# A state-space block with a quantised FFN on one core: Exp bounded on ScalarE, the state turned by blocks and transfers and added by GpSimd, and a new order on every engine

## The edit

Four things. (1) Softplus: Relu on ScalarE forms r = max(0, 17 - u) from PSUM, Exp forms exp(17 - r) = exp(min(u, 17)), Ln follows on the same engine; the cap on VectorE is gone. (2) For all items but the last two, `mix` no longer transposes `s_buf` on TensorE. VectorE turns it in 32x32 blocks into `gate`, sixteen transfers from SyncE's queue move the blocks into `s_tok`, and GpSimd adds `s_tok` to `x1` in the step after; the statistics of `x1` wait for that. (3) The order within a step is new on all five engines. (4) Some waits move with their buffers (`ssm_out`, `silu_gate`, `z_hi_of`, `delta_of`, `hidden_state`). The first FFN buffer is now `s_tok`, so its load comes after the last addition.

The diff, with unchanged lines left out, as are the declarations of the new semaphores and `SP_BOUND = 17.0` in place of `EXP_CAP`:

```diff
@@ -85,6 +85,7 @@
         cd_b = sb("cd_b", [P, CD])
+        sp_b = sb("sp_b", [P, HD + 1])
         g_row = sb("g_row", [P, D])
@@ -124,6 +125,9 @@
         z_lo = sb("z_lo", [P, CD, L], F32R)
+        s_blk = gate[:, :, :].rearrange("p c l -> p (c l)")
+        s_tok_row = sb("s_tok", [P, TT * XW])
+        s_tok = s_tok_row[:, 0:TT * D].rearrange("p (j f) -> p j f", j=4)
         x1 = sb("x1", [P, 2, TT, XW])
@@ -153,8 +157,7 @@
-        x1_extra = sb("x1_extra", [P, TT * XW])
-        x1_in = [rows(x1_extra[:, :]), rows(xn_row[:, :])]
+        x1_in = [rows(s_tok_row[:, :]), rows(xn_row[:, :])]
         x1_in += [rows(temps[:, k * TT * XW:(k + 1) * TT * XW]) for k in range(4)]
@@ -238,6 +242,10 @@
             return isinstance(n, int) and n == B - 1
+
+        def by_blocks(n):
+
+            return not (isinstance(n, int) and (n < 0 or n >= B - 2))
@@ -300,6 +308,17 @@
                 sp.dma_start(x_in[32 * g:32 * g + 32, 0, :, :], x_plain[0, 32 * g:32 * g + 32]).then_inc(d_x[0], 16)
+            def move_s(n):
+
+                if not by_blocks(n):
+                    return
+                sp.wait_ge(v_sT, n + 1)
+                wait(sp, g_x1s, CD * n)
+                groups = s_blk.rearrange("p (g f) -> p g f", g=4)
+                for g in range(4):
+                    for j in range(4):
+                        sp.dma_start(s_tok[32 * g:32 * g + 32, j, :], groups[32 * j:32 * j + 32, g, :]).then_inc(d_sT, 16)
+
             w_dram = {"w1": w1T, "dl": dlT, "A": AT, "B": BT, "C": CT, "D": DT, "w2": w2T, "w3": w3T}
@@ -338,19 +357,21 @@
                 load_residual(t - 2)
-                store_x1(t - 3, 1 - u)
                 if not absent(t + 1) and not (isinstance(t, int) and t == -1):
                     move_x(t + 1, 1 - u)
+                store_x1(t - 3, 1 - u)
                 if not absent(t + 3):
                     load_x(t + 3, 1 - u)
+                move_s(t - 2)
...
                 if last(t):
-                    load_x1(0)
                     sp.wait_ge(v_xnlo, CD * B)
                     load_x1(1)
+                    sp.wait_ge(g_x1s, CD * (B - 2))
+                    load_x1(0)
@@ -395,7 +416,7 @@
                         pe.wait_ge(v_init, 2)
-                if k == 0 and j == 0:
+                if j == 0:
                     pe.wait_ge(v_xslo, CD * n + CD)
@@ -465,18 +486,18 @@
                     return
-                if half == 0:
-                    pe.wait_ge(a_s, CD * n + CD)
                 if absent(n + 2):
...
-                for e in range(2):
-                    for k in range(CD):
-                        pe.matmul(mb[:, half, e * D + k * P:e * D + (k + 1) * P],
-                                  s_buf[:, k, (2 * half + e) * P:(2 * half + e + 1) * P], ident[:, :],
-                                  is_transpose=True, start=(e == 0 and k == 0), stop=True, skip_group_check=True)
+                if not by_blocks(n):
+                    pe.wait_ge(a_s, CD * n + CD)
+                    for e in range(2):
+                        for k in range(CD):
+                            pe.matmul(mb[:, half, e * D + k * P:e * D + (k + 1) * P],
+                                      s_buf[:, k, (2 * half + e) * P:(2 * half + e + 1) * P], ident[:, :],
+                                      is_transpose=True, start=(e == 0 and k == 0), stop=True, skip_group_check=True)
                 for k in range(CD):
@@ -484,8 +505,9 @@
                         tok = slice((2 * half + e) * P, (2 * half + e + 1) * P)
-                        for z, w in ((z_hi, w_hi), (z_hi, w_lo), (z_lo, w_hi)):
-                            done = pe.matmul(acc, z[:, k, tok], w["w3"][:, k, :], start=False, stop=True,
+                        for q, (z, w) in enumerate(((z_hi, w_hi), (z_hi, w_lo), (z_lo, w_hi))):
+                            done = pe.matmul(acc, z[:, k, tok], w["w3"][:, k, :],
+                                             start=by_blocks(n) and k == 0 and e == 0 and q == 0, stop=True,
                                              skip_group_check=True)
@@ -494,33 +516,30 @@
                 transpose_x(t, 0)
+                transpose_x(t, 1)
                 hidden_product(t - 1, 1 - u, 1, DL)
+                skip_product(t - 2, u, 0)
+                skip_product(t - 2, u, 1)
                 hidden_product(t - 1, 1 - u, 1, A)
-                hidden_product(t - 1, 1 - u, 0, B_)
-                transpose_x(t, 1)
-                skip_product(t - 2, u, 0)
-                if absent(t - 1):
-                    skip_product(t - 2, u, 1)
                 state_product(t - 2, u, 0)
-                if not absent(t - 1):
-                    skip_product(t - 2, u, 1)
                 hidden_product(t - 1, 1 - u, 2, DL)
...
                 hidden_product(t - 1, 1 - u, 3, DL)
+                hidden_product(t - 1, 1 - u, 0, B_)
                 hidden_product(t - 1, 1 - u, 2, A)
...
                 gate_product(t - 2, 0)
+                hidden_product(t - 1, 1 - u, 1, B_)
                 gate_product(t - 2, 1)
-                hidden_product(t - 1, 1 - u, 1, B_)
                 front_product(t, 0)
...
                 hidden_product(t - 1, 1 - u, 2, B_)
+                mix(t - 2, 0)
                 hidden_product(t - 1, 1 - u, 3, B_)
-                mix(t - 2, 0)
                 mix(t - 2, 1)
@@ -586,19 +605,29 @@
+            def below_bound(n, j):
+
+                if absent(n):
+                    return
+                if first(n):
+                    act.wait_ge(v_wlo, 2)
+                    act.wait_ge(v_spb, 2)
+                act.wait_ge(p_dl, HD * n + j + 1)
+                act.activation(softp[:, j % 2, :], hb[:, 3 * (j % 2), :], ACT.Relu, scale=-1.0,
+                               bias=sp_b[:, j:j + 1]).then_inc(a_relu, 1)
+
             def exp_u(n, j):
...
                     return
-                if isinstance(n, int) and n == 0:
-                    act.wait_ge(v_wlo, 2)
-                act.wait_ge(p_dl, HD * n + j + 1)
-                act.activation(softp[:, j % 2, :], hb[:, 3 * (j % 2), :], ACT.Exp, bias=col("dl_b", j)).then_inc(a_exp, 1)
+                act.wait_ge(a_relu, HD * n + j + 1)
+                act.activation(softp[:, j % 2, :], softp[:, j % 2, :], ACT.Exp, scale=-1.0,
+                               bias=sp_b[:, HD:HD + 1]).then_inc(a_exp, 1)
...
                     return
-                act.wait_ge(v_cap, HD * n + j + 1)
+                act.wait_ge(a_exp, HD * n + j + 1)
                 act.activation(softp[:, j % 2, :], softp[:, j % 2, :], ACT.Ln, bias=1.0).then_inc(a_ln, 1)
@@ -666,7 +695,12 @@
                 act.wait_ge(p_ssm, CD * n + m + 1)
-                wait(act, p_mix, 2 * n)
+                if hi:
+                    wait(act, p_gate, CD * n)
+                elif by_blocks(n - 1):
+                    wait(act, v_sT, n)
+                else:
+                    wait(act, p_mix, 2 * n)
                 out_, done = (s_hi, a_shi) if hi else (s_buf, a_s)
@@ -674,12 +708,15 @@
                 act.wait_ge(p_gate, CD * n + m + 1)
+                if by_blocks(n - 1):
+                    wait(act, d_sT, 2 * P * n)
                 act.activation(gate[:, m, :], mb[:, m, :], ACT.Silu).then_inc(a_gate, 1)
...
                 act.wait_ge(v_z, CD * n + m + 1)
+                wait(act, p_mix, 2 * n)
                 act.activation(z_hi[:, m, :], z_buf[:, m, :], ACT.Copy).then_inc(a_zhi, 1)
@@ -734,55 +771,61 @@
             def step(t, u):
+                below_bound(t - 1, 0)
                 exp_u(t - 1, 0)
+                ln_1p(t - 1, 0)
                 xn_hi_of(t, u, 0)
-                ln_1p(t - 1, 0)
+                hidden_hi(t - 2, u, 3)
+                below_bound(t - 1, 1)
                 exp_u(t - 1, 1)
-                hidden_hi(t - 2, u, 3)
+                ln_1p(t - 1, 1)
                 xn_hi_of(t, u, 1)
...
                     split_hi_of("B")
-                ln_1p(t - 1, 1)
+                    normalise_x(1, 1)
+                ssm_out(t - 2, 0, False)
+                below_bound(t - 1, 2)
                 ssm_out(t - 2, 0, True)
-                ssm_out(t - 2, 0, False)
-                normalise_x(t + 1, 1 - u)
                 if last(t - 1):
...
                     normalise(1)
+                exp_u(t - 1, 2)
+                ln_1p(t - 1, 2)
                 decay(t - 1, 0)
-                exp_u(t - 1, 2)
+                ssm_out(t - 2, 1, True)
                 ssm_out(t - 2, 1, False)
-                ssm_out(t - 2, 1, True)
+                below_bound(t - 1, 3)
                 exp_u(t - 1, 3)
                 decay(t - 1, 1)
-                ln_1p(t - 1, 2)
                 ln_1p(t - 1, 3)
...
                 silu_gate(t - 2, 0)
+                if not first(t):
+                    normalise_x(t + 1, 1 - u)
                 silu_gate(t - 2, 1)
...
                 centre_tap(t, 0)
+                centre_tap(t, 1)
                 z_hi_of(t - 2, 1)
-                centre_tap(t, 1)
```

(119 more changed lines are left out.)

## The program it belongs to

```python
def lin(x, w, b=0): return einsum('bld,od->blo', x, w) + b
def ssm(x):                              # x: layernormed input
    x = silu(depthwise_conv3(lin(x, w1)) + conv_b)
    x_delta = softplus(lin(x, dl_w, dl_b))
    A_bar = exp(-x_delta * lin(x, A_w, A_b))
    h = cumsum(lin(x, B_w, B_b) * cumprod(A_bar, axis=1), axis=1)
    s = lin(h, C_w, C_b) + lin(x, D_w, D_b)
    z = s * silu(lin(s, w2))
    return s + lin(z, w3)
def ffn(x):                              # x: layernormed
    xn = layernorm(x, 1e-3) * ln_gamma + ln_beta
    w_q, beta = ternary(weight)          # gamma: one maximum over the whole batch
    gamma = max(abs(xn))
    return clip(xn * 128 / gamma) @ w_q * (gamma * beta / 128)
x = x + ssm(layernorm(x))
x = x + ffn(layernorm(x))
```

## The kernel as it stood

| what | before |
|---|---|
| time, median of 3 | 1299.88 us (1299.14 to 1300.19) |
| profiled execution, its span | 1298.69 us, 1296.9 us |
| VectorE busy | 1254.2 us, 97% |
| TensorE busy | 1215.7 us, 94% |
| ScalarE busy | 937.3 us, 72% |
| GpSimd busy | 540.6 us, 42% |
| VectorE, each of 128x512: scan | 1.20 to 1.30 us |
| scalar_tensor_tensor from PSUM | 0.74 us |
| tensor_tensor | 0.66 to 0.68 us |
| statistics of an item (4 x 0.40 us) | 1.38 us |
| ScalarE activation 128x512 | 0.62 to 0.68 us |
| window 200 to 1000 us: VectorE, TensorE, ScalarE, GpSimd busy | 800.0, 795.2, 588.8, 332.1 us |

### Its profile

How to read it: one execution, slowest core, us unless ns; L and a number is a source line. 1 busy time by engine, 2 the same in 40 slices (tenths; PEclk the granted TensorE clock), 3 DMA queues, 4 the chain that set the end, 5 groups by cost and what they waited for, 6 DMA issues and landing times. The chain is left out here.

```text
span 1296.9 us, 20059 instructions
## 1 busy us (share of the span) xinstructions
PE 1215.7 (94%) x6029; PEld 1012.5 (78%) x6029; DVE 1254.2 (97%) x2031; ACT 937.3 (72%) x1560; POOL 540.6 (42%) x520
## 2 busy tenths in 40 slices
PE   3899999999999999999999999999999999967776
PEld 2688888888888888888888888888888888757775
DVE  6989999999999999999999999999999999979998
ACT  5667777777777777777777777777777776657884
POOL 1234434434443444334433434444444433326666
PEclk8899999999999999999999999999999999988999
DMA  6212122222212222212112212212222111134884
GB/s 174 70 33 66 50 62 62 62 61 62 65 49 65 65 65 65 65 50 63 53 60 62 61 62 61 64 53 61 65 65 65 49 46 53 39 125 160 281 261 162
DMA packets 103718, 102.47 MB, mean 79 GB/s; under 512 B 12288, under 2 KB 95232, under 8 KB 103680
## 3 DMA queue, kind: packets, MB, share of 16 engines
q1 hardware_dynamic: 103680, 102.02, 26.0%
HBM read 53.09 MB, written 32.63 MB: 66 GB/s over the span
## 5 line engine op out<-in xcount | busy, mean ns | idle before, releaser
L1201 POOL TENSOR_TENSOR h_lo<-temps,h_hi 128x512 fp32r<-128x512 f32 x128 | 216.5, 1701 | 229.1 <-ACT h_hi L616 229.1
L1209 POOL TENSOR_TENSOR z_lo<-z_buf,z_hi 128x512 fp32r<-128x512 f32 x64 | 82.0, 1300 | 226.9 <-ACT z_hi L683 226.9
L896 DVE TENSOR_TENSOR_SCAN temps<-temps 128x512 f32<-128x512 f32 x128 | 165.7, 1295 | 0.1
L916 DVE TENSOR_TENSOR_SCAN temps<-temps 128x512 f32<-128x512 f32 x128 | 154.8, 1209 | 0.0
L608 ACT ACTIVATE temps<-temps 128x512 f32<-128x512 f32 x128 | 80.6, 630 | 62.3 <-DVE temps L896 59.4
L602 ACT ACTIVATE temps<-temps 128x512 f32<-128x512 f32 x128 | 77.0, 627 | 63.9 <-DVE temps L871 63.7
L384 PE MATMUL hidden_banks<-xs_hi,dl_hi 128*128 128x512 f32 x256 | 102.2, 399 | 12.6 <-DVE xs_lo L972 11.0
L1187 POOL TENSOR_SCALAR x_tmp<-x_mv 128x4 f32<-128x4 f32 x32 | 27.4, 856 | 201.0 <-DVE x_mv L1012 201.0
L450 PE MATMUL misc_banks<-h_hi,C_hi 128*128 128x512 f32 x256 | 103.5, 404 | 5.5 <-POOL h_lo L1201 5.5
L616 ACT ACTIVATE h_hi<-temps 128x512 fp32r<-128x512 f32 x128 | 77.0, 624 | 36.3 <-DVE temps L916 36.3
L386 PE MATMUL hidden_banks<-xs_hi,dl_lo 128*128 128x512 f32 x256 | 102.2, 399 | 0.0
(11 more groups left out here) (205 smaller groups left out, 3820.8 us busy)
## 6 DMA issues: line engine op xcount, KB each, us to landing
x_in<-x SPq DMA_DIRECT2D x128, 128.0 KB, 2.6
x_res<-x SPq DMA_DIRECT2D x32, 512.0 KB, 3.5
xn<-x_in SPq DMA_DIRECT2D x496, 32.0 KB, 1.9
x_scratch<-x SPq DMA_DIRECT2D x30, 516.0 KB, 2.7
temps<-x_scratch SPq DMA_DIRECT2D x12, 516.0 KB, 4.9
out<-temps SPq DMA_DIRECT2D x12, 512.0 KB, 4.0
out<-x SPq DMA_DIRECT2D x6, 512.0 KB, 3.2
runs<-x_scratch SPq DMA_DIRECT2D x4, 516.0 KB, 4.5
```

The costliest lines, as they stand in the source:

```text
L896: dve.tensor_tensor_scan(out=cumul[:, j % 2, :], data0=delta[:, j % 2, :], data1=delta[:, j % 2, :], initial=0.0, op0=ALU.add, op1=ALU.byp ...
L916: dve.tensor_tensor_scan(out=hsum[:, j % 2, :], data0=gated[:, j % 2, :], data1=gated[:, j % 2, :], initial=0.0, op0=ALU.add, op1=ALU.bypa ...
L1201: pool.tensor_tensor(h_lo[:, r, j, :], hsum[:, j % 2, :], h_hi[:, r, j, :].bitcast(F32), ALU.subtract).then_inc(g_hlo, 1)
L1209: pool.tensor_tensor(z_lo[:, m, :], z_buf[:, m, :], z_hi[:, m, :].bitcast(F32), ALU.subtract).then_inc(g_zlo, 1)
```

## On the chip

The edit cost 4.7% of the run time.

The kernel after takes 1360.41 us (1357.83 to 1363.59), the kernel before in the same comparison 1299.51 us. The ratio is 1.0472, interval 1.0457 to 1.0487: 61 us slower. 1281 us was forecast, with a range of 1263 to 1306.

The account below looks back on a forecast made before the run. VectorE and TensorE were taken to bound the step, both falling to 33.6 to 33.8 us; over about 30 steps that saved 30 us, 1270 us. About half lost to the loop and small waits gave 1281 us, range 1263 to 1306.

Parts of the forecast that it names:

- Two engines bound the step, and both must get shorter: Mid-run steps: VectorE repeats every 34.65 us without a gap, TensorE is as dense; any gain must shorten both.
- VectorE saves 2.44 us of caps and pays 1.23 us for a transpose, 1.0 us net, and ends at 33.65 us: VectorE's step: four caps of 0.61 us go, one transpose comes; overlapping ends counted, 1.0 us net.
- GpSimd's additions cost only their own time: GpSimd's two additions of the turned state take 1.30 to 1.70 us each, if like its subtractions, before x1_stats.
- the loop: State transpose, sixteen SyncE transfers, GpSimd additions, x1_stats, next transpose: 33.6 to 34.5 us, just above VectorE's 33.65.
- the new orders cost only small waits: In the steps, about half the gain was expected lost to the loop and small waits of the new orders.
- The four Relus on ScalarE cost nothing: ScalarE's softplus gains four Relus, 2.7 us on a 72% share, and loses a detour over VectorE; counted as nothing.
- The first and last steps and the FFN stage hardly move: Outside the long middle of the run, times were expected to hardly change; no size was given.
- The way to the other side: Additions of 2.3 us or more, or holes in the Exp-scans-products chain: 35.1 us steps, 1313 us; slower had chance 0.21.

## Review

### Why the prediction was wrong

The forecast was 1281 us; the kernel takes 1360.4 us, 61 us more than before. The direction was wrong.

**Main cause.** GpSimd and VectorE take turns at SBUF, instruction by instruction, where VectorE's instruction has two SBUF inputs. The change puts two additions of 128x512 on GpSimd beside VectorE's splits (`s_lo` and `xn_lo`, subtractions of an operand's high part), and its new order puts the extrema (the running maximum and minimum) beside GpSimd's split h_lo. In the step after, one s_lo takes 1.61 us and one xn_lo 1.68 us beside 0.68 us for their twins, and the second extremum 2.31 us beside 1.21 us. With the additions left out and everything else kept, both splits are at 0.66 and 0.68 us and the kernel takes 1323.2 us. With the statistics of the input item (`x_in`) put ahead of the extrema, a swap of two neighbours, it takes 1308.4 us. With both, 1298.3 us. The step is 36.46 us in the kernel after, 34.94 us without the additions, 33.9 or 35.6 us with the swap, and 34.00 us with both. The gains (37, 52 and 62 us) do not add up, because the swap also moves the splits relative to the additions and so frees them in most steps.

The Trainium skill, in "SBUF — State Buffer", section "SBUF: two separate sides", states this as an exclusive lock on a port pair held for the whole instruction, for VectorE's instructions with two SBUF inputs or in a 2-port mode, the loser fully blocked. The trace agrees: a blocked instruction is longer by what is left of the other's 1.2 to 1.3 us.

**Two engines bound the step, and both must get shorter.** Right. With softplus alone moved to ScalarE, VectorE was idle 42 of 800 us, TensorE was full, and the kernel took 1296.8 us, 2.6 us less than before.

**VectorE saves 2.44 us of caps and pays 1.23 us for a transpose, 1.0 us net, and ends at 33.65 us.** As a sum of the work it was near. With softplus alone moved, VectorE was busy 1.9 us a step less than before; the transpose takes 1.14 us from its start to the next, so the net is 0.8 us. What the sum held at nothing is that other instructions change their length when their neighbours change. The before step had about 1.1 us of stretching (0.45 and 0.35 us in two of the four caps, which gave their mean of 0.61 us, and 0.32 us in a scan), the after step 3.3 us (1.10 us in the extremum, 0.93 and 1.00 us in the splits, 0.25 us in a scan). That is 2.2 us more; undisturbed, four caps (1.35 us) outweigh the transpose by 0.2 us, which leaves 2.0 us. Measured, the step grew by 1.8 us, 43 us between the second and the last item. Without its stretching the after step would be some 33.2 us.

**GpSimd's additions cost only their own time, 1.30 to 1.70 us each, and only through the loop; the new orders cost only small waits.** This step failed. On GpSimd the additions take 1.63 us in the mean, inside the estimate, and the statistics that need them start 3 us after they end, so the loop did not bind in the kernel after. Their cost arose on VectorE, as 1.9 us of longer splits a step, and that of the new order as 1.1 us of a longer extremum; neither is a wait. The loop itself was sized well: from the end of the transpose to the end of the additions it measures 15.0 us, where 14.7 to 15.5 us were forecast, and from the statistics to the end of the next transpose 18.4 us, where 18.6 us were.

**The four Relus on ScalarE cost nothing.** Right; with softplus alone moved, TensorE stayed full and the time fell.

**The first and last steps and the FFN stage hardly move.** Wrong by 15 us at the end. The first FFN item is loaded into the buffer of the turned state and so after the last additions, while ScalarE's order takes that item up before the last state output; ScalarE waits 8.5 us and VectorE 13.2 us. With the two normalise calls moved to the end of their step the kernel takes 1348.5 us, 11.9 us less. With the state turned by TensorE again and the swap made, the end is still 7.6 us longer than before; what in the new orders makes it so stays open.

**The way to the other side was named as additions of 2.3 us or waits in the chain, with 1313 us.** Neither happened: the additions took 1.63 us in the mean, and VectorE shows hardly a wait in the steps. The loss was in VectorE's own busy time.

With all three places removed (additions left out, swap, late normalise) the kernel takes 1288.7 us, so they account for 72 us. That this lies within 8 us of the forecast is in part luck: that run has no additions, and the 1281 us allowed about 11 us for the loop and small waits. The sum of the bare work was 1270 us, 30 us less than before; in this run the steps gave 18 us, and the start and the end took back 7.

What stays open is which side gets in when both ask. In the swapped order, additions that arrive 0.35 us before the next split starts get in ahead of it, and at 0.13 us they are shut out for the rest of the splits; this is two cases, not a rule. Nor was it tried to keep the additions and give VectorE single-input work beside them.

### What to carry to other kernels

Before work goes to GpSimd, list which VectorE instructions will run beside it and how many have two SBUF inputs (the caps, with one, were stretched as well); each meeting costs up to one whole GpSimd instruction on the engine that may be the bound one, and every change of order moves all the meetings. A profile hides this as busy time: compare the durations of twins of one shape, minimum against maximum, and take the undisturbed one as the floor of what the removal of an instruction gives. Here four caps took 2.16 us of a step as they stood, would have taken 1.35 us undisturbed, and their removal alone gave VectorE 1.9 us. When a buffer gets a second use, follow who loads it next, and which engine's fixed order waits behind that load.

### What the runs showed of the hardware that was not expected

- Tiny GpSimd work is drawn out too: a tensor_scalar of 128x4 took 0.20 us alone and 1.08 us behind a VectorE extremum. VectorE's splits beside such tiny work kept their 0.66 to 0.68 us.
- VectorE's work with one operand in PSUM (0.74 us), its statistics (1.39 us for four) and its 32x32 transposes (1.21 us) kept their durations beside GpSimd; tensor_tensor with both inputs in SBUF (0.68 to 1.68 us), the scans, whose two inputs are one tile (1.20 to 2.23 us), and the caps (0.42 to 0.87 us) did not.
- The additions' rows of 32 elements cost nothing extra: the shortest addition took 1.19 us, the shortest contiguous subtraction of the same size 1.27 us.
- Swapping two neighbours of one engine, with the same work, was worth 52 us of 1360.
